# Layer 1 of a two-layer image kernel: another order of its steps on four engines, last taps in pairs, and v's DFT tiles multiplied on their way out of PSUM

## The chip, the cores and the metric

One core of one Trainium2 chip runs the whole program. The metric is device microseconds of one execution. The kernel before took 31204.06 us (median of 3 runs, 31194.20 to 31227.16).

## The reference, cut to what matters

The input is 8 images of 64 x 256 x 256 in float32. Layer 0 (convolutions, two attentions, group norms) is not touched by the change. Layer 1 normalises, makes q, k, v and a value with a 1x1 and a depthwise 3x3 convolution, takes 8x8 patch FFTs of q, k and v, and builds three inverse FFTs from their magnitudes and phases:

```python
hidden = jnp.einsum('bchw,oc->bohw', x, w_hidden)
hdw = lax.conv_general_dilated(hidden, w_dw, (1, 1), 'SAME', ...)      # 3x3, one filter per channel
q, k, v, v_value = jnp.split(hdw, 4, axis=1)                           # 76 channels each
qf, kf = rfft2(patch(q)), rfft2(patch(k))
vf = _replace_denormals(rfft2(patch(v)) * fft_param)
qk = _replace_denormals(qf * kf)
out1 = irfft2(|vf| * exp(i (arg qf - arg kf)))
out2 = irfft2(|qk| * exp(i arg vf))
out3 = irfft2(|qk| * exp(i (arg qf - arg kf)))
cat = concat(v_value * layernorm(out1), v_value * layernorm(out2), v_value * layernorm(out3))
return einsum('bchw,oc->bohw', cat, w_proj)                            # and x is added
```

## The kernel before, in words

The eight images run one after the other; each goes through layer 0 and then through 128 steps of layer 1 (`NSB`), loops of eight steps written out. A step handles four blocks of 16 x 8 pixels; four steps make one row of patches. All engines run the same step number m at about the same time, but on blocks of different age, and each engine's queue is strictly in the order in which its `layer1` writes it. Semaphores count finished work. The parts of a step are these, with the lines of the kernel before:

- PE (`layer1`, L640): `idft(m-3)` (L578, 12 passes; a float32 matmul is two), `conv(m)` (L589: four tiles of 128 pixels x 304 channels, each five matmuls; the first four contract 128 rows, the last one, L606, 64), `transpose_cat(m-4)` (L618), `dft(m)` (L608: six tiles c = 0 to 5, two each for q, k and v, in PSUM banks 2, 3, 4, 2, 3, 4, so c = 3 waits until c = 0 has left its bank) and `project(m-4)` (L631).
- ACT (L767): guards `over` of block m-1 (L776, L779), four evacuations of `conv` (L765), squares (L800, L802), squares of deviations of block m-3 (L795), evacuation of the transposes (L810), logarithm (L813), six copies of the DFT tiles into `spec` (L819), three small functions of the layer norm (L825 to L829), and `root` (L834). The copies into `spec` wait for `outs_done` of block m-2 (L816), since `spec` has two buffers.
- POOL (L875): three products with the value (L880, block m-3), the sum of squares `n2` (L887, block m-1), two sums of logarithms (L891, L893), and the product of v's two DFT tiles with the parameters (L897, block m).
- DVE (L1248): `normalise_rows` in three steps of four (L1244), `residual1(m-5)` (L1234), `spectra(m-2)` (L1173 to L1186; its last instruction raises `outs_done`), `deviations(m-3)` (L1198, L1200), `normalised(m-4)` (L1213 to L1223), `guard(m-1)` (L1149), `crossed(m-1)` (L1159, L1164, L1165; it waits for `idft` of block m-3, since `cross` has two buffers) and `variances(m-3)` (L1205, L1208).
- SP (L432 to L446) loads rows into one buffer `xraw`, and stores and loads `ostage`, all in one queue.

The waits that the prediction follows are these:

```python
# ACT, layer1
            if s >= 2:
                act.wait_ge(outs_done, b * NSB + m - 1)
# PE, dft
                if 6 * t + k >= 3:
                    pe.wait_ge(ft_done, b * USES + use(n, t, k) - 2)
# DVE, crossed
            if t >= 2:
                dve.wait_ge(idft_done, b * 3 * NSB + 3 * n - 3)
```

Of the kernel before, what the change touches and what calls it, by code (L numbers as in the profile page):

```python
# [22 lines left out]
HW = W // 2  # L23
# [5 lines left out]
E = 76  # L29
E4 = 4 * E  # L30
# [18 lines left out]
def build(nc, B, io, out):  # L49
    ctx = ExitStack()  # L50
    with ctx:
# [94 lines left out]
        n2 = carve(NF2, 3 * SBN).rearrange("p (a n) -> p a n", a=3)  # L146
        lnn = carve(NF2, 3 * SBN).rearrange("p (a n) -> p a n", a=3)
        lsum = carve(NF2, SBN)
        root = carve(NF2, SBN)
# [82 lines left out]
        vpar_done = sem("v_times_param")  # L232
# [104 lines left out]
        def _(sp):  # L337
# [12 lines left out]
            with sp.Fori(0, B) as b:  # L350
# [80 lines left out]

                load_rows(0)  # L432
                for k in range(2):
                    load_residual(k, k)
                sp.wait_ge(yp_done, b * PROWS + 1)
                load_rows(1)
                with sp.Fori(1, PROWS // 2) as i:
                    for k in range(2):

                        sp.wait_ge(yp_done, b * PROWS + i * 2 + k)  # L440
                        load_rows(i * 2 + k)
                        store_rows(i * 2 + (k - 2), k)
                        sp.wait_ge(st_sems[k], b * 512 + i * 32)
                        load_residual(i * 2 + k, k)
# [9 lines left out]
        def _(pe):  # L454
# [18 lines left out]
            with pe.Fori(0, B) as b:  # L473
# [115 lines left out]
                def conv(n, t, row):  # L589

                    k = (t // SBROW) % 2
                    if t % SBROW == 0:
                        pe.wait_ge(yp_done, b * PROWS + row + 1)
                    for q in range(BLK):
                        if 4 * t + q >= 2:
                            pe.wait_ge(hdw_done, b * 4 * NSB + 4 * n + (q - 1))
                        c0 = HW * (q // 2) + 32 * (t % SBROW) + 16 * (q % 2)
                        o = psum[:, q % 2, 0:E4]

                        def pixels(half, a, dx):  # L600
                            return ynorm[0:64 * half, k, a, c0 + dx:c0 + dx + 16, :].rearrange("p w r -> p (w r)")

                        for dx in range(3):
                            mm(o, pixels(2, 0, dx), WA[:, dx, :], start=(dx == 0), stop=False)  # L604
# [3 lines left out]
                def dft(n, t):  # L608

                    pe.wait_ge(hdw_done, b * 4 * NSB + 4 * n + 4)  # L610
                    for k in range(6):
                        if 6 * t + k >= 3:
                            pe.wait_ge(ft_done, b * USES + use(n, t, k) - 2)
# [728 lines left out]
```

## Time and profile before

| what | us |
|---|---|
| median of 3 runs | 31204.06 |
| the profiled execution's own time | 31272.32 |
| its span, first to last instruction | 31270.7 |
| PE matmul busy in the span | 27707.1 (89%) |
| DVE busy | 25719.3 (82%) |
| ACT busy | 16897.8 (54%) |
| POOL busy | 12122.9 (39%) |
| mean granted TensorE clock | 0.952 of full speed |

Times are microseconds from the span's start. A busy PE is not a PE at its peak, since the ends of matmuls are modelled; the distance between two starts is the firmer number. A timeline row is: start, duration, engine, line, operation, output and inputs, how many instructions are merged in it, and in brackets how long the engine was idle before it and what ended that. "arena" is one large SBUF tensor that holds all tiles of layer 1, so lines tell more than names.

### The profile page before, as it was taken

Reading aid. Unit: us, or ns where it says so; the run is one execution under the profiler, and the core shown is the slowest. Engines: PE = TensorE matmul, PEld = TensorE weight load, DVE = VectorE, ACT = ScalarE, POOL = GpSimd, SP = SyncE. Lnnn points to the kernel's source line nnn. Section 1 sums busy time; section 2 is a strip of 40 time slices with the busy share of each in tenths; the row PEclk is TensorE's granted clock in tenths of the full one; section 3 lists DMA queues with packets and bytes.
Section 4 is the critical chain, followed back from the end, with each engine's and each line's share of the span. In section 5 each row is a group of like instructions: output and inputs, shape, how many; then the busy total and the mean of one; then the engine's idle time right before and its main releaser. Section 6 shows DMA issues by size and latency. Waiting matters only on the chain.

```text
span 31270.7 us, 398411 instructions
## 1 busy us (share of the span) xinstructions
PE 27707.1 (89%) x108858; PEld 16166.8 (52%) x108858; DVE 25719.3 (82%) x38255; ACT 16897.8 (54%) x33368; POOL 12122.9 (39%) x8196
## 2 busy tenths in 40 slices
PE   7799987999879998799987999879998799987999
PEld 3455534555345554455544555445554455544555
DVE  7688876888778887788877888778887788877888
ACT  4455554555555555555554555545555555554555
POOL 1344413444134441344414444144441444414444
PEclk9899988999889998899988999989999899998999
DMA  1211112111121111211112111121111211112111
GB/s 25 67 37 37 34 23 67 36 37 34 25 69 37 35 32 24 69 37 37 31 24 69 37 37 31 24 69 37 37 31 23 70 36 37 33 22 70 37 37 31
DMA packets 1035091, 1236.21 MB, mean 40 GB/s; under 512 B 47658, under 2 KB 966806, under 8 KB 966934
## 3 DMA queue, kind: packets, MB, share of 16 engines
q1 hardware_dynamic: 1033623, 1222.66, 16.8%
q14 instruction: 1282, 10.50, 0.1%
q8 instruction: 186, 3.05, 0.0%
HBM read 951.54 MB, written 270.86 MB: 39 GB/s over the span
## 4 chain that ended last, share of the span: by engine, by line
issue 45%; PE 27%; POOL 18%; ACT 4%; DMA 3%; SPq 1%; DVE 1%; ACTq 1%; POOLq 1%; DVEq 0%
PE psum L604 9%; POOL arena L880 5%; POOL arena L887 5%; PE psum L606 4%; POOL arena L897 3%; PE psum L605 3%; PE psum L614 3%; PE psum L586 2%; DMA x_scratch<-arena 2%; POOL arena L893 2%; PE psum L636 2%; PE psum L587 2%; ACT arena L813 2%; POOL arena L891 2%; POOL arena L848 2%
## 5 line engine op out<-in xcount | busy, mean ns | idle before, releaser
L880 POOL TENSOR_TENSOR arena<-arena 128x304 f32<-128x304 f32 x3072 | 4271.3, 1415 | 9865.8 <-ACT arena L795 9865.8
L604 PE MATMUL psum<-WA,arena 128*128 128x304 f32 x24576 | 7294.8, 433 | 194.6 <-DVE arena L1244 194.6
L765 ACT ACTIVATE arena<-psum 128x304 f32<-128x304 f32 x4096 | 1737.6, 424 | 8637.7 <-PE psum L606 8637.7
L604 PEld LDWEIGHTS psum<-WA,arena 128*128 128x128 f32 x24576 | 4421.3, 190 | 2683.7 <-issue 1469.2
L1058 DVE SCALAR_TENSOR_TENSOR arena<-arena,tap_w 128x512 f32<-128x512 f32 x4096 | 3094.7, 756 | 145.4
L606 PE MATMUL psum<-WB,arena 64*128 64x304 f32 x8192 | 3180.3, 468 | 0.0
L605 PE MATMUL psum<-WB,arena 128*128 128x304 f32 x8192 | 2767.6, 419 | 0.0
L614 PE MATMUL psum<-arena,FI 128*80 128x304 f32 x6144 | 2138.3, 430 | 609.1 <-ACT arena L819 609.1
L848 POOL TENSOR_TENSOR arena<-arena 128x512 f32<-128x512 f32 x512 | 652.5, 1274 | 5122.7 <-ACT arena L703 5122.7
L819 ACT ACTIVATE arena<-psum 80x304 f32<-80x304 f32 x6144 | 2342.0, 415 | 407.9 <-PE psum L614 218.2
L1149 DVE SCALAR_TENSOR_TENSOR arena<-arena 80x1216 f32<-80x1216 f32 (+1 forms) x2048 | 2480.0, 1251 | 41.4 <-ACT arena L776 41.4
L887 POOL TENSOR_TENSOR arena<-arena 80x912 f32<-80x912 f32 x1024 | 2413.6, 2357 | 173.5 <-ACT arena L802 173.3
L1244 DVE TENSOR_SCALAR arena<-arena,cols 64x2048 f32<-64x2048 f32 (+1 forms) x768 | 1728.0, 2252 | 877.2 <-DMA arena<-x_scratch 868.9
L586 PE MATMUL psum<-arena,GR 80*128 80x304 f32 x6144 | 2209.0, 441 | 26.8 <-issue 26.8
L897 POOL TENSOR_TENSOR arena<-arena,param 80x608 f32<-80x608 f32 x1024 | 1831.6, 1789 | 931.1 <-ACT arena L819 930.6
L614 PE MATMUL psum<-arena,FR 128*80 128x304 f32 x6144 | 2115.5, 426 | 18.3 <-ACT arena L765 18.3
L587 PE MATMUL psum<-arena,GI 80*128 80x304 f32 x6144 | 2102.5, 424 | 0.0
L683 ACT ACTIVATE arena<-psum,cols 64x512 f32<-64x512 f32 (+1 forms) x3312 | 2078.3, 650 | 32.2
L606 PEld LDWEIGHTS psum<-WB,arena 64*128 64x128 f32 x8192 | 1206.7, 185 | 1688.5 <-issue 1688.5
L1159 DVE TENSOR_TENSOR arena<-arena 80x1216 f32<-80x1216 f32 x1024 | 2075.2, 2027 | 0.0
L479 PE MATMUL psum<-cols,consts 128*128 128x1 f32 x128 | 37.5, 362 | 2142.1 <-DVE cols L998 2084.8
L1234 DVE TENSOR_TENSOR arena<-arena,psum 128x256 f32<-128x256 f32 x1024 | 430.5, 420 | 1765.3 <-PE psum L636 1748.9
(162 smaller groups left out, 51735.8 us busy)
## 6 DMA issues: line engine op xcount, KB each, us to landing
arena<-x_scratch SPq DMA_DIRECT2D x1024, 512.0 KB, 8.2
arena<-in_x SPq DMA_DIRECT2D x512, 512.0 KB, 6.8
x_scratch<-arena SPq DMA_DIRECT2D x256, 512.0 KB, 6.9
arena<-x_scratch SPq DMA_DIRECT2D x512, 256.0 KB, 4.0
out<-arena SPq DMA_DIRECT2D x512, 256.0 KB, 3.3
arena<-band_scratch SPq DMA_DIRECT2D x8, 1344.0 KB, 6.3
band_scratch<-arena SPq DMA_DIRECT2D x1, 1344.0 KB, 4.8
x_scratch<-padrow SPq DMA_DIRECT2D x16, 64.0 KB, 2.0
```

Source lines behind the costliest of these rows:

```text
L586: mm(o, GR[:, :], z[:, 0, :], start=True, stop=False)
L587: mm(o, GI[:, :], z[:, 1, :], start=False, stop=True).then_inc(idft_done, 1)
L604: mm(o, pixels(2, 0, dx), WA[:, dx, :], start=(dx == 0), stop=False)
L605: mm(o, pixels(2, 1, 0), WB[:, 0, :], start=False, stop=False)
L606: mm(o, pixels(1, 1, 2), WB[0:64, 1, :], start=False, stop=True).then_inc(conv_done, 1)
L614: mm(psum[0:NF2, 2 + k % 3, 0:SBN], (FR, FI)[k % 2][:, :], hdw[:, t % 4, :, (k // 2) * E:(k // 2) * E + E], start=True, stop=True).then_in ...
L819: fn(spec[:, s % 2, c, :], psum[0:NF2, 2 + c % 3, 0:SBN], ACT.Copy).then_inc(ft_done, 1)
L880: last = tt(dev[:, (s - 3) % 2, j], dev[:, (s - 3) % 2, j], hdw[:, (s - 3) % 4, :, 3 * E:E4], ALU.mult)
L887: tt(n2[:, :, :], sv[:, :, 0, :], sv[:, :, 1, :], ALU.add).then_inc(n2_done, 1)
L897: tt(v, v, param[:, :].unsqueeze(1).to_broadcast([NF2, 2 * BLK, E]), ALU.mult).then_inc(vpar_done, 1)
L1058: i = v.scalar_tensor_tensor(o, rows, tap_w[:, k:k + 1], o, ALU.mult, ALU.add)
L1149: v.scalar_tensor_tensor(z, over[:, k0:k1, :].rearrange(flat), THR, z, ALU.subtract, ALU.min).then_inc(done, 1)
```

## The change

- DVE's order becomes: `normalise_rows`, `guard`, `crossed`, `deviations`, `residual1`, `normalised`, `spectra`, `variances`, and a new `v_times_param(m)`, which reads DFT tiles c = 4 and 5 from PSUM, multiplies by the parameters and writes `spec`.
- ACT copies only c = 0 to 3. Its order becomes: guards, both squares, value copy, squares of deviations, evacuations 0 and 1, logarithm, evacuations 2 and 3, root, transposes, copies of `spec`, layer norm.
- POOL's order becomes `n2`, two sums, three products; its product with the parameters is gone. `n2` and `root` get two buffers.
- PE does the four tiles of `conv` in two pairs. Banks are 0, 1, 4, 0 (before 0, 1, 0, 1). The last taps of a pair come one behind the other, one on rows 0 to 63 and one on rows 64 to 127 (the shifted copy of the pixels that `ynorm` holds there; `WB` gets the ninth tap on both halves).
- SP loads row j+1 where it loaded row j.

```diff
+        EMPTIED = 7 * NSB
+        conv_bank = (0, 1, 4, 0)
+        def tout(m, s, k):
+            return 7 * m - 12 + k if s < NSB else 7 * NSB - 12 + 3 * (m - NSB) + k
+        def out_(m, s, k):
+            return 4 * m + k if s < 4 else 7 * m - 9 + k
...
+                def turn(i, k, more):
+                    if more:
+                        sp.wait_ge(yp_done, b * PROWS + i * 2 + (k + 1))
+                        load_rows(i * 2 + (k + 1))
+                    store_rows(i * 2 + (k - 2), k)
+                    sp.wait_ge(st_sems[k], b * 512 + i * 32)
+                    load_residual(i * 2 + k, k)
...
+                    for h in range(2):
+                        q = 2 * pair + h
+                        o = psum[:, conv_bank[q], 0:E4]
+                        if q < 2 and t >= 1:
+                            pe.wait_ge(hdw_done, b * 4 * NSB + 4 * n - 2 * q)
+                        if q == 2 and t >= 1:
+                            pe.wait_ge(vft_done, b * 2 * NSB + 2 * n)
+                        if q == 3:
+                            pe.wait_ge(hdw_done, b * 4 * NSB + 4 * n + 1)
                         for dx in range(3):
+                            mm(o, pixels(q, slice(0, 128), 0, dx), WA[:, dx, :], start=(dx == 0), stop=False)
+                        mm(o, pixels(q, slice(0, 128), 1, 0), WB[:, 0, :], start=False, stop=False)
+                    for h in range(2):
+                        rows = slice(64 * h, 64 * h + 64)
+                        mm(psum[:, conv_bank[2 * pair + h], 0:E4], pixels(2 * pair + h, rows, 1, 2 - h), WB[rows, 1, :],
+                           start=False, stop=True).then_inc(conv_done, 1)
...
                     for k in range(6):
+                        if k < 3 and t >= 4:
+                            pe.wait_ge(ft_done, b * EMPTIED + tout(n, t, k) + 1)
...
+                        if k >= 3:
+                            pe.wait_ge(ft_done, b * EMPTIED + out_(n, t, k - 3) + 1)
...
                 def transpose_cat(n, t, m, s):
...
+                    pe.wait_ge(vft_done, b * 2 * NSB + (2 * m if s < NSB else 2 * NSB))
+                    pe.wait_ge(ft_done, b * EMPTIED + tout(m, s, 0))
+                    if s < NSB:
+                        pe.wait_ge(hdw_done, b * 4 * NSB + 4 * m + 3)
...
                         if s >= 2:
                             act.wait_ge(outs_done, b * NSB + m - 1)
-                        for c in range(6):
+                        for c in range(4):
...
-                        pool.wait_ge(ft_done, b * USES + use(m, s, 5) + 1)
-                        v = spec[:, s % 2, 4:6, :].rearrange("p a (b e) -> p (a b) e", e=E)
-                        tt(v, v, param[:, :].unsqueeze(1).to_broadcast([NF2, 2 * BLK, E]),
-                           ALU.mult).then_inc(vpar_done, 1)
...
+                def v_times_param(n, t):
+                    if t >= 2:
+                        dve.wait_ge(outs_done, b * NSB + n - 1)
+                    for c in (4, 5):
+                        dve.wait_ge(dft_done, b * USES + use(n, t, c) + 1)
+                        v.tensor_tensor(spec[:, t % 2, c, :].rearrange("p (b e) -> p b e", e=E),
+                                        psum[0:NF2, 2 + c % 3, 0:SBN].rearrange("p (b e) -> p b e", e=E),
+                                        param[:, :].unsqueeze(1).to_broadcast([NF2, BLK, E]),
+                                        ALU.mult).then_inc(vft_done, 1)
...
-                    if s >= 5:
-                        residual1(m - 5, s - 5, (m - 5) // 8 + 1 if isinstance(m, int) else g + (s % LBODY >= 5))
-                    if 2 <= s < NSB + 2:
-                        spectra(m - 2, s - 2)
-                    if 3 <= s < NSB + 3:
-                        deviations(m - 3, s - 3)
-                    if 4 <= s < NSB + 4:
-                        normalised(m - 4, s - 4)
                     if 1 <= s < NSB + 1:
                         guard(m - 1, s - 1)
                         crossed(m - 1, s - 1)
                     if 3 <= s < NSB + 3:
+                        deviations(m - 3, s - 3)
+                    if s >= 5:
+                        residual1(m - 5, s - 5, (m - 5) // 8 + 1 if isinstance(m, int) else g + (s % LBODY >= 5))
+                    if 4 <= s < NSB + 4:
+                        normalised(m - 4, s - 4)
+                    if 2 <= s < NSB + 2:
+                        spectra(m - 2, s - 2)
+                    if 3 <= s < NSB + 3:
                         variances(m - 3, s - 3)
+                    if s < NSB:
+                        v_times_param(m, s)
```

## Rows read from the trace of the kernel before

**Rows 1.** windows view, image 1, first L1205 to last: PE, PEld, DVE, ACT, POOL busy

```profile
5111.30:7873.90 2762.60, 2669.73 (x11018) 1592.65 (x11018) 2413.98 (x3377) 1546.14 (x3267) 1320.25 (x884) 0.99 0.15 34
```

**Rows 2.** windows view, same stretch, L1205 alone (one in each step)

```profile
5111.30:7873.90 2762.60, 139.17 (x128) 0.99 0.15 34
```

**Rows 3.** timeline of PE in one step of image 0

```profile
2499.85 1.80 PE L604 MATMUL psum<-WA,arena 128*128 128x304 f32 x6
...
2502.10 0.78 PE L606 MATMUL psum<-WB,arena 64*128 64x304 f32 x2
2502.80 1.80 PE L604 MATMUL psum<-WA,arena 128*128 128x304 f32 x6
...
2509.40 0.74 PE L614 MATMUL psum<-arena,FI 128*80 128x304 f32 x2 [0.54 <-ACT arena L819]
...
2511.09 1.66 PE L636 MATMUL psum<-arena,WP 128*64 128x256 f32 x12
2512.69 0.78 PE L586 MATMUL psum<-arena,GR 80*128 80x304 f32 x2
...
2515.35 0.68 PE L587 MATMUL psum<-arena,GI 80*128 80x304 f32 x2
```

**Rows 4.** timeline of ACT in the same step

```profile
2500.28 1.14 ACT L795 ACTIVATE arena<-arena 128x304 f32<-128x304 f32 x3
2502.91 0.42 ACT L765 ACTIVATE arena<-psum 128x304 f32<-128x304 f32 x1 [1.49 <-PE psum L606]
2503.23 1.20 ACT L800 ACTIVATE arena<-arena 80x1216 f32<-80x1216 f32 x1
2504.34 0.70 ACT L802 ACTIVATE arena<-arena 80x608 f32<-80x608 f32 x1
...
2508.08 0.96 ACT L813 ACTIVATE arena<-arena 80x912 f32<-80x912 f32 x1
2508.95 1.02 ACT L819 ACTIVATE arena<-psum 80x304 f32<-80x304 f32 x3
```

**Rows 5.** timeline of DVE, that step and the one ahead of it

```profile
2488.08 2.15 DVE L1244 TENSOR_SCALAR arena<-arena,cols 64x2048 f32<-64x2048 f32 x1
2491.00 0.42 DVE L1234 TENSOR_TENSOR arena<-arena,psum 128x256 f32<-128x256 f32 x1 [0.77 <-PE psum L636]
2491.34 1.22 DVE L1173 TENSOR_TENSOR arena<-arena 80x304 f32<-80x304 f32 x1
2492.48 0.46 DVE L1174 TENSOR_TENSOR arena<-arena 80x304 f32<-80x304 f32 x1
...
2496.10 0.46 DVE L1198 TENSOR_REDUCE arena<-psum 128x4 f32<-128x304 f32 x1
...
2498.77 0.16 DVE L1213 SCALAR_TENSOR_TENSOR arena<-arena 128x12 f32<-128x12 f32 x1
...
2500.33 2.74 DVE L1149 SCALAR_TENSOR_TENSOR arena<-arena 80x1216 f32<-80x1216 f32 x2
2503.00 2.05 DVE L1159 TENSOR_TENSOR arena<-arena 80x1216 f32<-80x1216 f32 x1
2505.08 0.98 DVE L1164 TENSOR_TENSOR arena<-arena 80x304 f32<-80x304 f32 x1
2505.99 2.39 DVE L1165 TENSOR_TENSOR arena<-arena 80x304 f32<-80x304 f32 x1
2508.30 1.09 DVE L1205 TENSOR_REDUCE arena<-arena 128x12 f32<-128x912 f32 x1
```

**Rows 6.** timeline of POOL, the same stretch

```profile
2490.75 1.48 POOL L897 TENSOR_TENSOR arena<-arena,param 80x608 f32<-80x608 f32 x1
2501.49 4.24 POOL L880 TENSOR_TENSOR arena<-arena 128x304 f32<-128x304 f32 x3 [9.27 <-ACT arena L795]
2505.70 2.35 POOL L887 TENSOR_TENSOR arena<-arena 80x912 f32<-80x912 f32 x1
```

**Rows 7.** groups by line and shape: the 1,216-element guard

```profile
L1149 DVE SCALAR_TENSOR_TENSOR arena<-arena 80x1216 f32<-80x1216 f32 x1024 | 1455.6, 1422 | 41.4 <-ACT arena L776 41.4
```

More of the change, by code:

```diff
@@ L434, in _ @@
                     load_residual(k, k)
-                sp.wait_ge(yp_done, b * PROWS + 1)
-                load_rows(1)
-                with sp.Fori(1, PROWS // 2) as i:
+                for j in (1, 2):
+                    sp.wait_ge(yp_done, b * PROWS + j)
+                    load_rows(j)
+                with sp.Fori(1, PROWS // 2 - 1) as i:
                     for k in range(2):
[L440 to L444, printed above, removed]
+                        turn(i, k, True)
+                for k in range(2):
+                    turn(PROWS // 2 - 1, k, k == 0)
                 for k in range(2):
@@ L587, in idft, with conv, pixels @@
                         mm(o, GI[:, :], z[:, 1, :], start=False, stop=True).then_inc(idft_done, 1)
-                def conv(n, t, row):
+                def conv(n, t, row, pair):
                     k = (t // SBROW) % 2
-                    if t % SBROW == 0:
+                    if t % SBROW == 0 and pair == 0:
                         pe.wait_ge(yp_done, b * PROWS + row + 1)
[L594 to L601, printed above, removed]
-                        for dx in range(3):
-                            mm(o, pixels(2, 0, dx), WA[:, dx, :], start=(dx == 0), stop=False)
-                        mm(o, pixels(2, 1, 0), WB[:, 0, :], start=False, stop=False)
-                        mm(o, pixels(1, 1, 2), WB[0:64, 1, :], start=False, stop=True).then_inc(conv_done, 1)
+                    def pixels(q, rows, a, dx):
+                        at = HW * (q // 2) + 32 * (t % SBROW) + 16 * (q % 2) + dx
+                        return ynorm[rows, k, a, at:at + 16, :].rearrange("p w r -> p (w r)")
+                    for h in range(2):
[7 more added lines that the diff above has]
+                            pe.wait_ge(hdw_done, b * 4 * NSB + 4 * n + 1)
+                        for dx in range(3):
+                            mm(o, pixels(q, slice(0, 128), 0, dx), WA[:, dx, :], start=(dx == 0), stop=False)
[4 more added lines that the diff above has]
+                           start=False, stop=True).then_inc(conv_done, 1)
@@ L796, in layer1 @@
                     if s < NSB:
+                        evacuate(m, s, 0)
+                        evacuate(m, s, 1)
+                    if new:
+                        act.wait_ge(n2_done, b * NSB + n + 1)
+                        fn(lnn[:, :, :], n2[:, k], ACT.Ln).then_inc(ln_done, 1)
+                    if s < NSB:
                         evacuate(m, s, 2)
+                        evacuate(m, s, 3)
                     if new:
-                        act.wait_ge(guard_qk, b * NSB + n + 1)
-                        fn(squares[:, 0:4, :], spec[:, k, 0:4, :], ACT.Square)
-                        act.wait_ge(guard_v, b * NSB + n + 1)
-                        fn(squares[:, 4:6, :], spec[:, k, 4:6, :], ACT.Square).then_inc(sq_done, 1)
-                    if s < NSB:
-                        evacuate(m, s, 3)
+                        act.wait_ge(lsum_done, b * NSB + n + 1)
+                        if t >= 2:
+                            act.wait_ge(ratio_done, b * NSB + n - 1)
+                        fn(root[:, k, :], lsum, ACT.Exp, scale=-0.5).then_inc(root_done, 1)
                     if s >= 4:
@@ L969, in _ @@
                                 wdb[64 * q:64 * q + 64, 6 + q, :], ALU.mult)
[L970 removed]
+            for q in range(2):
+                v.tensor_tensor(WB[64 * q:64 * q + 64, 1, :], whT[64 * q:64 * q + 64],
+                                wdb[64 * q:64 * q + 64, 8, :], ALU.mult)
             for matrix, factor in ((FR, -SCALE), (FI, -SCALE), (GR, SCALE ** -2), (GI, SCALE ** -2)):
```

68 lines of the change are left out of this document (31 added, 37 removed).

## The prediction

> **What bounds it now.** I read the windows view first, for layer 1 alone: every line that the change touches runs there, bar one set-up product. From an image's first L1205 to its last pass 2762.60 us [rows 1], and L1205 starts 128 times [rows 2], so a step takes 2762.60 / 127 = 21.75 us, and eight images hold 1,024 steps. PE is busy for 97% of that stretch, DVE for 87%, at a granted clock of 0.99 [rows 1]. Next the timelines of one step. PE runs through, apart from 0.54 us ahead of DFT tile 3, where it waits for an ACT copy [rows 3]; DVE waits 0.77 us for `project` ahead of L1234 [rows 5]. So PE sets the pace, and DVE is close behind. Last I read why DVE is that close. A 304-element product takes 0.46 us (L1174), but L1164 took 0.98; the 1,216-element product L1159 took 2.05, though a guard of that size takes 1.42 [rows 5, 7]; in both cases POOL was in its own products [rows 6]. Each short POOL product costs a two-input DVE instruction 0.52 to 0.63 us. L1165 took 2.39, 1.93 over its price, until just after L887 had ended (2508.05 against 2508.38) [rows 5, 6]. L1200 and L1234, with one input in PSUM, never meet this; L1234 took its 0.42 [rows 5].
>
> The Trainium skill (SBUF — State Buffer, section "Who interferes with whom") says that DVE with two SBUF inputs and GpSimd lock each other out, and that the loser blocks for the whole instruction. The rows agree on who blocks, and differ on the price: less than a POOL instruction's whole length, as its start still overlaps.
>
> **The parts.** *Paired taps.* A tile takes 2.95 us from L604 to L604 [rows 3]. A pass costs 0.26 (the ten of `idft` from 2512.69 to 2515.35 take 0.266 each with one slow start [rows 3]), so the last tap with the changes of mode around it is worth 2.95 - 8 x 0.26 = 0.87. A pair saves between 0.35 (the mode changes alone: 0.87 less two passes) and 0.87 (both taps side by side); the trace has no pair on two row halves. The nearest row is L636, whose 12 passes of 256 columns on two column halves take 1.60 us to L586's start [rows 3], against 12 x 0.22 = 2.6 one by one, so I take 0.87: 1.74 a step, at least 0.70. The transposes now wait for evacuation 2, an estimated 0.6 (the end of the last pass, a copy of 0.42 [rows 4], two hand-overs), and the 0.54 wait should go, as L813 leaves the place between the transposes and the copies. PE alone would need 21.75 - 0.54 - 1.74 + 0.60 = 20.1, or 21.1 with the lesser saving.
>
> *ACT and POOL lose work* (two copies; L897, 1.48 [rows 6]). Neither is the bound, so this alone is worth nothing.
>
> *DVE gains two PSUM products*, each of L1174's size (0.46) and with one input in PSUM, as L1234. Bounds: 0.34 each (L1234 to the next start, a smaller tile), and 0.98 (L1164, held up by POOL). I take 0.47, since L1234 ran beside POOL's L897 in its 0.42 [rows 5, 6].
>
> *SP and rows.* Four loads per row are issued a step earlier, ahead of a store and its wait; the store had waited for a later DVE step anyway. Two steps of lead cover the transfer: no cost, no gain. If that cover went, a wait would return on L1244, which has 0.44 us to give (below).
>
> *The new orders are the term that decides.* ACT's copies into `spec` still wait for `spectra(m-2)`. Before, that ran early in DVE's step; now it is DVE's last big part. Behind the copies stand DFT tiles 3 to 5, `project` and the next `idft` on PE, and `crossed` on DVE waits for that `idft`; `spectra` stands behind `crossed`. So a ring closes once a step. From E, the end of `spectra`, in us:
>
> - wait and copy 0 until PE starts tile 3: 0.04 + 0.45 (2508.95 to 2509.40) [rows 3, 4]: E + 0.49
> - tile 3 to `project`: 1.69; to `idft`: 1.60; to the end of L587's last pair: 3.34 (2512.69 to 2516.03) [rows 3]; hand-over 0.05: E + 7.17
> - L1159: 1.42 [rows 7]: E + 8.59
> - L887 takes its turn. It asks at about E + 8.06: tile 5 is done at E + 2.2, its product at 2.7; L1244 2.15 makes 4.8; the guard 1.42 makes 6.2; the squares 0.04 + 1.11 + 0.70 [rows 4, 5]. The lock is free at 8.59 and held 2.0 (2508.05 less 2506.06, where L1164 ends) [rows 5, 6]: E + 10.59
> - L1164 0.33 after the lock (2508.05 to 2508.38 was L1165's), L1165 0.31 to the next start (0.47 less twice the 0.08 by which L1173 starts before L1234 ends): E + 11.23 [rows 5]
> - `deviations` 2.67 (2496.10 to 2498.77), `residual1` 0.34, `normalised` 1.56 (2498.77 to 2500.33) [rows 5]: E + 15.80
> - `spectra`: 3.62 from L1174 to L1198 [rows 5] plus 0.38 for an L1173 that nothing holds up (0.46 - 0.08) and 0.08 to the very end, 4.08 uncontended; with five POOL products against it, 5 x 0.57 = 2.85: E + 22.73
>
> Why all five collide: when `deviations` ends, ACT still has one square (0.45), two evacuations (0.32 apart) and the logarithm (0.96) ahead of it [rows 4], some 2.0 us, and DVE reaches `spectra` after 0.34 + 1.56 = 1.90. POOL's two sums and three products follow without a gap, and `spectra` still has six instructions.
>
> A step is then 22.73 us, 0.98 more than now. DVE's own queue makes no longer ring: tile 5's product (E + 2.7), L1244 and guards reach L1159 at E + 6.73, 0.44 early; in the fourth step, without rows, `over` and the guards are in time too. PE, with 20.1 to 21.1 of its own, would idle 1.6 to 2.6 us, mostly ahead of tile 3, so the paired taps, at 0.70 or at 1.74, and the shorter DFT wait buy nothing. Sum: 0.98 x 1,024 = 1,004 us over the profiled execution's 31272.32, which is 68 above the median; against the median, 31204 + 1,004 = 32,208, told as 32,210. Bounds from the rows: 0.52 to 0.63 for each short collision is -0.25 or +0.30 a step, 1.93 or 2.0 for L887 -0.07, hand-overs +-0.2; so 22.2 to 23.2 a step, 31,670 to 32,690. L1205 itself moves nothing: 1.12 us [rows 5] lie beside the ring.
>
> **Rivals.**
> - *POOL and DVE miss each other; PE sets the pace.* If the five short products fall on `deviations`, L1205 or the new PSUM products, the ring is 22.73 - 2.85 = 19.9, and PE's 20.1 to 21.1 decides: 1.65 to 0.65 a step less, so 29,510 to 30,540. For it: 4.9 us of DVE work per step locks nothing. Against it: the 2.0 against 1.9 above. It wins where the logarithm ends some 4 us later. Chance 0.16.
> - *The ring is slack.* If `idft` comes before `crossed` needs it (a copy earlier than I read, a shorter PE stretch), DVE's own sum remains: 16.8 uncontended (2.67, 0.34, 1.56 and 4.0 as above; estimates, instructions less their overlaps, for L1244 2.0, guards 2.04, `crossed` 2.22, `variances` 1.2, new products 0.8) plus 1.83 and 2.85 of blocking, 21.5; the fourth step, without L1244 but waiting for ACT's guard, about 20.8. Mean 21.3, 0.43 less than now: 30,760; with a few tenths of the waits left, no change. Chance 0.12, a third of it within 0.2%.
> - *Slower still.* Each POOL product might block DVE for its whole length, say 0.82 instead of 0.57, and L887 for 2.35: 1.6 more a step, 33,850. The rows of L1164 and L1165 speak against it. Chance 0.06. The page of the Trainium skill named above (SBUF — State Buffer) states it so.
> - *The last taps don't run side by side.* PE would lose 1.0 of its 2.6 idle us; the forecast holds.
>
> **How the numbers follow.** The forecast has 0.66. Faster collects the first rival and two thirds of the second, 0.24; within 0.2% (about what a measurement of this kernel can tell from no change) 0.04; slower 0.66 + 0.06, 0.72. The range reaches from 30,760, the second rival, to 33,000, the forecast's upper bound with a little of the third; it leaves out the first rival and most of the third. Beside it, the likeliest case alone: 31,670 to 32,690.
>
> **What would show it.** In the changed profile: steps of 22.2 to 23.2 us; PE idle 1.5 us or more at DFT tile 3, released by ACT's copy, which in turn was released by DVE's last multiply of `spectra`; DVE idle some 0.4 us ahead of the large product of `crossed`, released by PE's `idft`; instructions of `spectra` at 0.9 to 1.3 us instead of 0.46 to 0.78, and the second or third part of `crossed` at 2.3; a pair of last taps in one tap's time. Steps below 21.5, or POOL's products beside `deviations`, would prove me wrong.

## The result, and the profile after

The changed kernel takes 33372.94 us (median of 4 runs, 33359.93 to 33379.74) against 31214.0 of the kernel before beside it: a ratio of 1.0692, 95% interval 1.0673 to 1.071. Slower was right. The size was not: +2,159 us instead of +1,004, past the range's end of 33,000.

The page of the changed kernel: busy time by engine, the instruction queue q8, and four groups (line, engine, operation | busy, mean ns | idle before, releaser).

```profile
PE 27164.6 (81%) x108858; PEld 16148.0 (48%) x108858; DVE 27154.4 (81%) x40304; ACT 16221.1 (49%) x31320; POOL 9349.7 (28%) x7172
...
q8 instruction: 1158, 18.97, 0.3%
...
L646 PE MATMUL psum<-arena,FI 128*80 128x304 f32 x6144 | 2373.3, 471 | 1676.7 <-ACT arena L857 1674.9
...
L601 PE MATMUL psum<-arena,GR 80*128 80x304 f32 x6144 | 2371.1, 470 | 534.1 <-issue 532.5
L1189 DVE TENSOR_TENSOR arena<-arena 80x1216 f32<-80x1216 f32 x1024 | 1644.3, 1606 | 1409.3 <-PE psum L602 1400.7
...
L857 ACT ACTIVATE arena<-psum 80x304 f32<-80x304 f32 x4096 | 1508.0, 416 | 2330.0 <-DVE arena L1216 2030.9
```

Read the last column. PE waits 1,675 us ahead of DFT tiles for ACT's copies (L857), the copies wait 2,031 us for the last multiply of `spectra` (L1216), and `crossed` (L1189) waits 1,401 us for the inverse DFT (L602). That is the ring that was forecast, each wait at its place. But L601 waits 532 us for "issue", which is no wait for another engine, and q8 brought 1,158 packets where the kernel before had 186: neither is in the prediction.

The windows view of the same stretch as [rows 1], with the same columns (PE, PEld, DVE, ACT, POOL busy, clock):

```profile
5373.78:8396.79 3023.01, 2604.16 (x11012) 1589.05 (x11009) 2581.72 (x3626) 1462.71 (x3016) 975.09 (x759) 0.95 0.14 32
```

3023.01 / 127 = 23.80 us a step, 2.05 more than before; times 1,024 that is 2.10 ms, nearly the whole difference of 2.16. The clock went from 0.99 to 0.95. Now an undisturbed step, on PE and on DVE (answers to [rows 3, 5]):

```profile
10512.93 0.78 PE L630 MATMUL psum<-WB,arena 64*128 64x304 f32 x4
10513.65 1.80 PE L625 MATMUL psum<-WA,arena 128*128 128x304 f32 x6
...
10522.56 0.68 PE L646 MATMUL psum<-arena,FR 128*80 128x304 f32 x2
10525.14 0.74 PE L646 MATMUL psum<-arena,FI 128*80 128x304 f32 x2 [1.91 <-ACT arena L857]
...
10526.83 1.66 PE L671 MATMUL psum<-arena,WP 128*64 128x256 f32 x12
10528.43 0.78 PE L601 MATMUL psum<-arena,GR 80*128 80x304 f32 x2
```

```profile
10499.64 2.00 DVE L1216 SCALAR_TENSOR_TENSOR arena<-arena 80x608 f32<-80x608 f32 x2
...
10508.95 1.42 DVE L1189 TENSOR_TENSOR arena<-arena 80x1216 f32<-80x1216 f32 x1 [0.38 <-PE psum L602]
10510.40 2.29 DVE L1194 TENSOR_TENSOR arena<-arena 80x304 f32<-80x304 f32 x1
...
10513.00 0.46 DVE L1238 TENSOR_REDUCE arena<-psum 128x4 f32<-128x304 f32 x1
...
10517.56 0.47 DVE L1203 TENSOR_TENSOR arena<-arena 80x304 f32<-80x304 f32 x1
10517.94 1.10 DVE L1204 TENSOR_TENSOR arena<-arena 80x304 f32<-80x304 f32 x1
10518.96 1.14 DVE L1206 TENSOR_TENSOR arena<-arena 80x304 f32<-80x304 f32 x1
10520.14 0.99 DVE L1208 TENSOR_TENSOR arena<-arena 80x304 f32<-80x304 f32 x1
10521.16 1.30 DVE L1210 SCALAR_TENSOR_TENSOR arena<-arena 80x608 f32<-80x608 f32 x1
10522.50 2.00 DVE L1216 SCALAR_TENSOR_TENSOR arena<-arena 80x608 f32<-80x608 f32 x2
```

From one end of L1216 (10501.64) to the next (10524.50) is 22.86 us; 22.73 was forecast. So the ring explains 1.1 of the 2.05 us. The other steps hold the rest. In the middle of the images, about one step in five takes 24 to 25 us, and every eighth, where the loop of eight steps returns, 29 to 31. The first four rows show PE in a step of 24.5, the rows below them PE at a loop return:

```profile
2706.49 0.74 PE L646 MATMUL psum<-arena,FI 128*80 128x304 f32 x2 [2.06 <-ACT arena L857]
2707.07 0.79 PE L646 MATMUL psum<-arena,FR 128*80 128x304 f32 x2
2707.66 1.22 PE L646 MATMUL psum<-arena,FI 128*80 128x304 f32 x2
2708.81 2.63 PE L671 MATMUL psum<-arena,WP 128*64 128x256 f32 x12
...
10573.17 2.60 PE L671 MATMUL psum<-arena,WP 128*64 128x256 f32 x12
10579.90 1.17 PE L601 MATMUL psum<-arena,GR 80*128 80x304 f32 x2 [4.13 <-issue]
10580.87 1.22 PE L602 MATMUL psum<-arena,GI 80*128 80x304 f32 x2
...
10585.94 3.15 PE L625 MATMUL psum<-WA,arena 128*128 128x304 f32 x6
```

After the idle 2.06 us, a DFT tile takes 1.22 us instead of 0.68, and the projection 2.63 instead of 1.66: half clock, 1.2 GHz in place of 2.4. Over the trace the clock fell to that level 552 times (88 before) and stayed there 5,394 us (3,015). At the loop's return PE is idle for 4.13 us with no engine to wait for, and the inverse DFT behind it runs at half clock as well. At each of the 112 returns q8 loads four packets of 16 KB within some 10 us, the first two at most 1.5 us apart; in straight code and later in the loop it loads one for every 256 PE instructions or so (median of the intervals). By that spacing it is the queue that brings PE its instructions.

### The profile page after: what moved, and what is told of

It reads as the page before. It is cut to its first block, busy times and chain, and to the rows that moved or that the text cites. A ratio compares the mean times of both kernels' runs of the same rounds, so it can differ in the third digit from the quotient of the medians.

```text
span 33358.1 us, 401548 instructions
## 1 busy us (share of the span) xinstructions
PE 27164.6 (81%) x108858; PEld 16148.0 (48%) x108858; DVE 27154.4 (81%) x40304; ACT 16221.1 (49%) x31320; POOL 9349.7 (28%) x7172
## 3 DMA queue, kind: packets, MB, share of 16 engines
q8 instruction: 1158, 18.97, 0.3%
## 4 chain that ended last, share of the span: by engine, by line
DVE 34%; issue 32%; PE 27%; DMA 2%; ACT 2%; POOL 2%; SPq 1%; ACTq 0%; DVEq 0%; POOLq 0%
PE psum L646 7%; PE psum L601 6%; PE psum L671 5%; PE psum L602 5%; DVE arena L1189 5%; DVE arena L1238 4%; DVE arena L1210 4%; DVE arena L1263 4%; DVE arena L1206 3%; DVE arena L1208 3%; DVE arena L1204 3%; DVE arena L1216 3%; DMA x_scratch<-arena 2%; PE psum L625 2%; POOL arena L881 1%
## 5 line engine op out<-in xcount | busy, mean ns | idle before, releaser
L915 POOL TENSOR_TENSOR arena<-arena 80x912 f32<-80x912 f32 x1024 | 2439.4, 2382 | 10421.7 <-ACT arena L821 10421.7
L831 ACT ACTIVATE arena<-arena 128x304 f32<-128x304 f32 x3072 | 1402.4, 457 | 5607.7 <-DVE arena L1240 5607.7
L646 PE MATMUL psum<-arena,FI 128*80 128x304 f32 x6144 | 2373.3, 471 | 1676.7 <-ACT arena L857 1674.9
L925 POOL TENSOR_TENSOR arena<-arena 128x304 f32<-128x304 f32 x3072 | 3568.2, 1185 | 201.6 <-ACT arena L831 201.6
L601 PE MATMUL psum<-arena,GR 80*128 80x304 f32 x6144 | 2371.1, 470 | 534.1 <-issue 532.5
L1189 DVE TENSOR_TENSOR arena<-arena 80x1216 f32<-80x1216 f32 x1024 | 1644.3, 1606 | 1409.3 <-PE psum L602 1400.7
L919 POOL TENSOR_TENSOR arena<-arena 80x304 f32<-80x304 f32 x1024 | 980.1, 957 | 6342.1 <-ACT arena L837 6342.1
L857 ACT ACTIVATE arena<-psum 80x304 f32<-80x304 f32 x4096 | 1508.0, 416 | 2330.0 <-DVE arena L1216 2030.9
L1179 DVE SCALAR_TENSOR_TENSOR arena<-arena 80x1216 f32<-80x1216 f32 (+1 forms) x2048 | 2163.3, 1095 | 510.6 <-ACT arena L813 502.8
L602 PE MATMUL psum<-arena,GI 80*128 80x304 f32 x6144 | 2282.2, 456 | 0.0
L646 PE MATMUL psum<-arena,FR 128*80 128x304 f32 x6144 | 2256.0, 451 | 28.1 <-ACT arena L802 28.1
L646 PEld LDWEIGHTS psum<-arena,FI 128*80 128x80 f32 x6144 | 849.7, 159 | 2759.0 <-ACT arena L857 2175.2
L662 PE MATMUL psum<-consts,arena 128*128 128x128 f32 (+1 forms) x12288 | 1607.0, 282 | 666.1 <-ACT arena L802 503.4
L1216 DVE SCALAR_TENSOR_TENSOR arena<-arena 80x608 f32<-80x608 f32 x2048 | 2093.1, 1059 | 53.1 <-DVE arena L1210 21.6
L819 ACT ACTIVATE arena<-arena 80x1216 f32<-80x1216 f32 x1024 | 1246.7, 1217 | 1769.0 <-DVE arena L1179 1769.0
```

What stands on the lines that cost most here:

```text
L601: mm(o, GR[:, :], z[:, 0, :], start=True, stop=False)
L602: mm(o, GI[:, :], z[:, 1, :], start=False, stop=True).then_inc(idft_done, 1)
L646: mm(psum[0:NF2, 2 + k % 3, 0:SBN], (FR, FI)[k % 2][:, :], hdw[:, t % 4, :, (k // 2) * E:(k // 2) * E + E], start=True, stop=True).then_in ...
L915: tt(n2[:, t % 2], sv[:, :, 0, :], sv[:, :, 1, :], ALU.add).then_inc(n2_done, 1)
L925: last = tt(dev[:, (s - 3) % 2, j], dev[:, (s - 3) % 2, j], hdw[:, (s - 3) % 4, :, 3 * E:E4], ALU.mult)
L1179: v.scalar_tensor_tensor(z, over[:, k0:k1, :].rearrange(flat), THR, z, ALU.subtract, ALU.min).then_inc(done, 1)
```

## The experiments

**1. Is the ring real?** One wait of ACT names another semaphore: `spec` may be refilled when `crossed` has read it, not only when `spectra` is done.

```diff
-                            act.wait_ge(outs_done, b * NSB + m - 1)
+                            act.wait_ge(prod_done, b * NSB + m - 1)
```

> The changed kernel, but ACT's copies of DFT tiles 0 to 3 wait for the products of crossed(m-2) instead of the end of spectra(m-2): tiles 0 to 3 of spec are last read there, and tiles 4 and 5, which spectra reads, are written by DVE itself. Theory (a ring through spectra, copy, tiles 3 to 5, project, idft, crossed sets the step, 22.85 us in the steps without another disturbance): the ring opens, PE's wait of 1.9 us ahead of tile 3 goes, DVE's own queue with POOL's collisions decides at 21.3 to 21.6 us a step, and the time falls from 33370 to 31500 to 32200, depending on how much of the stall at the loop's return stays. Rival (the ring isn't the bound; DVE with its collisions is): the wait goes and the step stays at 22.8 to 24, 33000 to 33400.

Measured 32220.09 us, ratio 1.0323 [1.0306, 1.034], 3.7 points below the changed kernel, just above the expected range; the median step is 22.13 us and not 21.3 to 21.6. In ordinary steps DFT tile 3 no longer waits, `crossed` no longer waits for PE, and VectorE is full. PE's idle time moved to the fourth tap set. The timeline of PE (the second row is tile 3), then of DVE:

```profile
10379.35 1.80 PE L625 MATMUL psum<-WA,arena 128*128 128x304 f32 x6 [1.74 <-ACT arena L802]
...
10385.83 0.68 PE L646 MATMUL psum<-arena,FI 128*80 128x304 f32 x2
```

```profile
10391.73 2.12 DVE L1179 SCALAR_TENSOR_TENSOR arena<-arena 80x1216 f32<-80x1216 f32 x2
10393.77 1.41 DVE L1189 TENSOR_TENSOR arena<-arena 80x1216 f32<-80x1216 f32 x1
10395.22 2.40 DVE L1194 TENSOR_TENSOR arena<-arena 80x304 f32<-80x304 f32 x1
```

The ring closed over that wait. The loop returns stayed at 29.5 us in the median (30.0 in the changed kernel, both from one start of `deviations` to the next), with 1,158 packets, so they belong to something else.

**2. The stall at the loop's return: first thoughts.** PE's body holds more wait instructions than before. Two tries: fewer waits in the changed kernel, and more in the kernel before.

```diff
-                        if k < 3 and t >= 4:
-                            pe.wait_ge(ft_done, b * EMPTIED + tout(n, t, k) + 1)
+                        if k == 0 and t >= 4:
+                            pe.wait_ge(ft_done, b * EMPTIED + tout(n, t, 2) + 1)
```

> The changed kernel, but PE waits once ahead of DFT tile 0 for all three copies of the transposes instead of once for each tile: two waits fewer in each of the eight steps of PE's loop. Theory (every eighth step is 29 to 30 us because PE's loop has become longer than what stays loaded, so that its code comes again by the instruction queue at every return, about ten 16 KB packets a round): the packets of that queue fall from 1158 to about the 186 of before, the long steps become 23 to 24 us, and the time falls by 600 to 900 us to about 32600. Rival (the stall at the return has to do with the ring or with what PE waits for): packets and time stay within 0.3% of 33370, or the time rises since tile 0 starts later.

```diff
 # kernel before, dft
-                    pe.wait_ge(hdw_done, b * 4 * NSB + 4 * n + 4)
+                    for _ in range(6):
+                        pe.wait_ge(hdw_done, b * 4 * NSB + 4 * n + 4)
```

> The kernel before, with the wait ahead of the first DFT tile written six times instead of once (always met at once after the first): only PE's code gets longer. Theory (code length): the packets of the second instruction queue rise from 186 to 1000 to 1300, a gap of about 4 us appears in PE at each return of the loop, every eighth step is 4 to 7 us longer, and the time rises by 500 to 900 us to about 31900. Rival (the stall comes with the new order alone): packets stay near 186 and the time within 0.3% of 31214.

One wait instead of three: 32396.4 us, ratio 1.0378 [1.0361, 1.0396], 150 packets; loop returns take 24.2 us. That is more than the expected gain, since the clock came back too, as two timeline rows of PE and then the windows row of image 1 show:

```profile
10402.80 0.74 PE L646 MATMUL psum<-arena,FR 128*80 128x304 f32 x2 [0.77 <-ACT arena L851]
...
10405.50 0.74 PE L646 MATMUL psum<-arena,FI 128*80 128x304 f32 x2 [0.94 <-ACT arena L857]
```

```profile
5235.72:8145.58 2909.86, 2512.95 (x11012) 1540.33 (x11008) 2631.79 (x3625) 1459.78 (x3016) 963.01 (x759) 0.99 0.14 32
```

The same idle time now lies in two pieces of under 1 us, and the clock fell 94 times. The step is 2909.86 / 127 = 22.91: the ring alone. The longer loop of the kernel before did nothing: 31213.58 us, ratio 1.000 [0.999, 1.001], 150 packets, although its waits came out as three more instructions a step, which makes its body as long as the changed kernel's (1,565 instructions from return to return). Length as such was not the cause.

**3. The clock by itself.** Three matmuls into a PSUM bank that the next convolution overwrites stand ahead of tile 3's wait; they compute nothing that is used.

```diff
+                        if k == 3:
+                            for _ in range(3):
+                                mm(psum[0:NF2, 0, 0:SBN], FR[:, :], hdw[:, t % 4, :, 0:E], start=True, stop=True)
                         if k >= 3:
                             pe.wait_ge(ft_done, b * EMPTIED + out_(n, t, k - 3) + 1)
```

> The changed kernel, with three extra DFT matmuls (six passes, 1.54 us) into the free bank 0 ahead of PE's wait for DFT tile 3, where PE is idle for 1.9 us; their result is overwritten. Theory (the idle time makes the granted clock fall to half, so that tiles 4 and 5 and project take 2.3 and 2.6 us instead of 1.7 and 1.6 in the steps of 24.5 us): most of the steps of 24.5 us become 22.9, the time at the lower clock falls from 5394 us towards the 3015 of before, and the time falls by 150 to 400 us although PE does more. Rival (those passes are slow for another reason): the steps of 24.5 us stay, and the time stays or rises.

Measured 32444.75 us, ratio 1.0395 [1.0378, 1.0412]: more work on PE, and 3 points faster. PE's timeline shows the filler in the gap (L646 here, tile 3 is L649); the clock fell 94 times:

```profile
10282.69 1.70 PE L646 MATMUL psum<-arena,FR 128*80 128x304 f32 x6
10284.75 0.74 PE L649 MATMUL psum<-arena,FI 128*80 128x304 f32 x2 [0.37 <-ACT arena L860]
```

It gained more than the clock was expected to give, since the stall at the loop's return went with it (150 packets). That left two explanations for the stall: PE's idle time, which both cures had removed, or the place of the code, which both had moved.

**4. Place or idle time?** A body of 1,565 instructions (counted between two returns) is 6.1 packets long and lies over seven or eight of them, by where it begins. Satisfied waits ahead of the loop, where PE waits for layer 1's statistics anyway, move it and leave the loop and its idle time alone.

```diff
+                for _ in range(103):
+                    pe.wait_ge(sar_done, b * UNITS + UNITS)
                 pe.wait_ge(ln_ready, b + 1)
```

> The changed kernel with 103 satisfied waits on TensorE ahead of its eight-step loop, where TensorE waits for layer 1's statistics anyway; the loop itself is untouched. In the changed kernel TensorE's instruction queue loads four 16 KB packets at once at every loop return and one more every 256 or so instructions; a body of 1,566 instructions is 6.1 packets long, and lies over seven or eight of them by where it begins. Theory (place): eight don't stay loaded, seven do; of the kernels run so far the body of the changed kernel and of the one with ACT's earlier copies reaches into an eighth by a little, that with three more matmuls a step and that with two waits less a step doesn't. About 100 instructions ahead move the loop's begin past a packet's edge: the queue's packets fall from 1,158 to about 150, the eighth step from 29.6 to about 24.5 us, the time by about 600 us to 32,650 to 32,850 us; the steps in between, and the clock's falls in them, stay. Rival (length or number of waits): packets stay at 1,158 or more, no time gained. Rival (TensorE's idle time of 2 us ahead of tile 3 lets the loaded code go, since the two kernels without the stall also had no such idle time): packets stay at 1,158, no time gained.

> The same with 259 waits in place of 103: about one whole packet of instructions. Theory (place): the loop lies against the packets as it did without them, so the stall is back: some 1,150 packets, the eighth step at 29 to 30 us, the time within 100 us of the changed kernel's 33,370 us. If only the way in had changed (a longer stretch ahead of the loop), it would stay without the stall at about 32,750 us, as the kernel with 103.

Two waits came out as one instruction: the trace holds 51 and 129 more an image, not 100 and 256. With 51: 32866.03 us, 1.052 [1.0502, 1.0538], some 16 us above the expected range. With 129: 32857.92 us, 1.0519 [1.0501, 1.0536]. Both have 150 packets and loop returns of about 24.2 us, and the idle time ahead of tile 3, 1.9 us in the median, is still there, so idle time is not what makes PE lose its code. The second was meant to bring the stall back and, at half the shift, did not. So once more with 515, which the trace shows as 257 instructions an image, one whole packet:

> The changed kernel with 515 satisfied waits ahead of TensorE's eight-step loop. Two such waits came out as one instruction (103 as 51 and 259 as 129 an image), so this is the shift by about 256 instructions, one whole packet, that the kernel with 259 was meant to be. Theory (place against the packets): the loop lies against them as in the changed kernel, and the stall is back: some 1,150 packets, the eighth step at 29 to 30 us, within 150 us of 33,370 us. Rival (any longer way into the loop takes the stall away, or the place matters in another way): some 150 packets and 32,820 to 32,900 us, as with 51 and 129 instructions.

```profile
q8 instruction: 1166, 19.10, 0.3%
```

Measured 33414.62 us, 1.0705 [1.0687, 1.0722]: the stall is back, with returns of 30.1 us in the median. (The row is the instruction queue's, from the page.) Shown, then: the stall depends on where the loop begins in PE's code; it is there with 0 and 257 instructions more ahead of it and gone with 51 and 129. A period of one packet fits these four. That the limit is seven packets against eight fits the length, but was not tried by itself.

The Trainium skill (Runtime: NRT & Kernel Launch, section "Instruction fetch mechanics") says that PE keeps 2,048 instructions, refilled in blocks of 256, and that a jump to code outside the loaded window, which it puts at two pages, forces a load before execution goes on. The packets' spacing agrees on 256. On the window the runs differ: bodies of six packets returned without a load in the kernels with 150 packets. By the 2,048 eight blocks are kept, so that a body over eight leaves no room for the next one ahead; that is an estimate, and no run here shows the eighth block as such.

Two kernels below with the PE code of experiment 2 lost their code in 13 scattered returns (267 packets), and the kernel before did in 4 of its 112 (186 packets, 36 more than the 150), so the place isn't everything near the limit. What decides those is open.

**5. v's tiles.** The part that gave the change its name, undone inside the new orders: two more ACT copies and POOL's pass back, VectorE's two products gone. The base is the kernel with one wait (1.0378).

```diff
+                        for c in (4, 5):
+                            act.wait_ge(dft_done, b * USES + use(m, s, c) + 1)
+                            fn(spec[:, s % 2, c, :], psum[0:NF2, 2 + c % 3, 0:SBN], ACT.Copy).then_inc(vft_done, 1)
...
+                        pool.wait_ge(vft_done, b * 2 * NSB + 2 * m + 2)
+                        v = spec[:, s % 2, 4:6, :].rearrange("p a (b e) -> p (a b) e", e=E)
+                        tt(v, v, param[:, :].unsqueeze(1).to_broadcast([NF2, 2 * BLK, E]), ALU.mult).then_inc(vpar_done, 1)
...
-                        v_times_param(m, s)
```

> The changed kernel with one wait for the transposes (32,396 us, steps of 22.86 us, no stall at the loop's return), and v's two tiles leaving PSUM as before: an ACT copy each, and POOL's pass over both behind its three products. Tells what the title's part is worth inside the new orders. Theory: the ring (spectra, ACT's copies, tiles 3 to 5, projection, inverse DFT, crossed) doesn't pass through the two products on VectorE, which stand in the 0.4 us or more that VectorE waits for the inverse DFT, so taking them off VectorE gains nothing; POOL's pass of about 2.35 us lies beside the row chunk and the guard, and v's half of the guard waits for it: no change to 1.1 us more a step, 32,400 to 33,500 us. Rival (VectorE's 0.94 us are on the path): 21.9 us a step, 31,400 to 31,600 us.

Measured 32526.3 us, 1.0419 [1.0401, 1.0436], 0.4 points above its base. From VectorE's timeline:

```profile
10280.22 2.15 DVE L1294 TENSOR_SCALAR arena<-arena,cols 64x2048 f32<-64x2048 f32 x1
10283.88 2.12 DVE L1189 SCALAR_TENSOR_TENSOR arena<-arena 80x1216 f32<-80x1216 f32 x2 [1.51 <-ACT arena L814]
10286.39 1.42 DVE L1199 TENSOR_TENSOR arena<-arena 80x1216 f32<-80x1216 f32 x1 [0.39 <-PE psum L603]
```

Without the products VectorE has 1.51 us of idle time ahead of the guard, and still 0.39 ahead of `crossed`: the ordinary step stays at 22.85. The ring passes v by. Moving v's tiles was worth a little (a return takes 25.3 instead of 24.2 us without it); the new orders cost the time.

**6. Can the new orders be faster than before?** First both cures together, the edits of experiments 1 and 2:

> The changed kernel with two edits together: ACT's copies of the DFT tiles wait for the products of the spectra's rows two blocks back instead of the whole of spectra (opens the ring), and TensorE waits once for all three copies of the transposes (1 wait in place of 3; took the stall at the loop's return away by itself). Theory: VectorE, with five operations that POOL lengthens, binds at about 22.1 us a step as with the first edit alone, and the stall of some 5.5 us in each of 112 loop returns is gone: 31,450 to 31,750 us, still slower than before. Rival (ring still closes over another wait, 22.85): 32,300 to 32,400 us. Rival (TensorE binds once the stall is gone, below 21.5 a step): under 31,000 us.

Measured 31557.35 us, 1.0101 [1.0084, 1.0118], inside the expected range: VectorE has next to no idle time left in a step of some 22 us, and POOL still lengthens `spectra`. So POOL's three products go one step later, ahead of its two sums:

```diff
+                    if 4 <= s < NSB + 4:
+                        pool.wait_ge(dsq_done, b * 3 * NSB + 3 * m - 9)
+                        for j in range(3):
+                            last = tt(dev[:, s % 2, j], dev[:, s % 2, j], hdw[:, s % 4, :, 3 * E:E4], ALU.mult)
+                        last.then_inc(vv_done, 1)
...
```

> The kernel before this one, and POOL's three products of the deviations moved one step later and ahead of the two sums, so that they run beside VectorE's deviations (which read PSUM) and not beside spectra (two operands in SBUF). Theory (POOL's hold on VectorE in spectra is what makes VectorE bind): VectorE's three large operations of spectra fall from 0.99, 1.31 and 2.00 us towards 0.47, 0.85 and 1.7, some 1.3 us a step; step 20.7 to 21.1 us, 30,000 to 30,600 us, 2 to 4% faster than before. Rival (ACT's first copy of the convolution now waits for the products, and TensorE for it): step 21.5 to 22.1, 31,000 to 31,700 us. Rival (the products hold something else up for as long, the normalisation ahead of all): no change against the kernel before this one.

A clear miss: 33419.98 us, 1.0699 [1.0681, 1.0717]. `spectra` did lose three of its five collisions (its last three operations took 0.47, 0.79 and 1.49 us), but the products ran straight behind `n2` (L915) and hit `crossed`, whose second part took 3.07 and third 1.09 us. The timelines of VectorE and of POOL:

```profile
10578.64 3.07 DVE L1195 TENSOR_TENSOR arena<-arena 80x304 f32<-80x304 f32 x1
10581.63 1.09 DVE L1196 TENSOR_TENSOR arena<-arena 80x304 f32<-80x304 f32 x1
```

```profile
10578.42 2.17 POOL L915 TENSOR_TENSOR arena<-arena 80x912 f32<-80x912 f32 x1 [12.14 <-ACT arena L821]
10580.56 2.86 POOL L919 TENSOR_TENSOR arena<-arena 128x304 f32<-128x304 f32 x3
```

`deviations` come later by that, then ACT's copy of the first tap set, then PE's fourth (idle 2.04 us in the median), and the clock fell 507 times. The place was wrong, not the idea: the products are now held until `crossed` is done.

```diff
+                        if s < NSB + 1:
+                            pool.wait_ge(cross_done, b * NSB + n + 1)
                         pool.wait_ge(dsq_done, b * 3 * NSB + 3 * m - 9)
```

> The kernel with ACT's earlier copies and one wait (31,557 us), and POOL's three products one step later, held back until VectorE's crossed is done, so that they lie beside deviations (which read PSUM) and neither beside crossed, as in the last try, nor beside spectra. Theory (it was the place of the products that cost the last try: they lengthened crossed to 3.07 and 1.09 us, so that deviations, ACT's copies of the convolution and TensorE came 2 us later): crossed back at 2.4 and 0.46, spectra's last three operations at 0.47, 0.79 and 1.49 as in the last try, VectorE some 1.4 us shorter a step; the next ring (v's products, row chunk, guard, crossed, deviations, ACT's copies, TensorE's fourth tap set to tile 5) about 21.0 us; 30,000 to 30,600 us, 2 to 4% faster than before. Rival (deviations are lengthened by the products too, or the products still hold up ACT's copies): 31,200 us or more.

Measured 31231.6 us, 1.0004 [0.9994, 1.0014]. Seven points better than the last try, but not the 2 to 4% expected: the step is 21.68, not 21.0. `crossed` and `spectra` are as short as hoped, and `deviations` are not lengthened; the rest is in two idle times, VectorE's ahead of v's product and PE's ahead of tile 0 (timelines of the two):

```profile
10112.77 0.98 DVE L1229 TENSOR_TENSOR arena<-psum,param 80x304 f32<-80x304 f32 x2 [1.12 <-PE psum L646]
```

```profile
10109.94 0.74 PE L646 MATMUL psum<-arena,FR 128*80 128x304 f32 x2 [0.77 <-ACT arena L851]
```

So v's products go behind the row chunk (VectorE had stood waiting for tile 5 with the row chunk queued behind), PE gets its three waits back, and 103 waits ahead of the loop take care of the place:

```diff
                     if 1 <= s < NSB + 1:
+                        v_times_param(m - 1, s - 1)
                         guard(m - 1, s - 1)
...
-                    if s < NSB:
-                        v_times_param(m, s)
```

> From the kernel with the products behind crossed (31,232 us, the same as before; its ring of 21.68 us runs over v's products, for which VectorE idles 1.1 us until tile 5 is done, the row chunk, guard, crossed, deviations, ACT's copies and TensorE's fourth tap set to tile 5): v's two products moved behind the row chunk, to the head of VectorE's next step; TensorE waits for the three copies of the transposes one by one again (it idled 0.77 us ahead of tile 0 with one wait); and 103 waits ahead of TensorE's loop against the stall at its return. Theory: VectorE's 1.1 us of idle time and most of the 0.77 us leave the ring; step 20.5 to 20.9 us where TensorE's own 20.1 us begin to bind, 30,000 to 30,700 us, 2 to 4% faster than before, with some 150 packets. Rival (ACT's copy of v's half for the guard now comes later and the guard with it, by as much as VectorE gains): 31,100 to 31,300 us. Rival (the stall returns in spite of the waits): 600 us more than either.

Measured 30406.19 us, 0.9737 [0.9724, 0.9751]: 2.6% faster than the kernel before, 9% faster than the changed one, with 150 packets. Its windows row of image 1, and DVE, without the idle time ahead of v's product:

```profile
4988.83:7653.06 2664.23, 2470.47 (x11008) 1545.19 (x11008) 2422.89 (x3625) 1494.22 (x3014) 878.87 (x759) 0.99 0.15 35
```

```profile
9668.40 2.16 DVE L1289 TENSOR_SCALAR arena<-arena,cols 64x2048 f32<-64x2048 f32 x1
9670.38 0.84 DVE L1231 TENSOR_TENSOR arena<-psum,param 80x304 f32<-80x304 f32 x2
9671.15 2.11 DVE L1184 SCALAR_TENSOR_TENSOR arena<-arena 80x1216 f32<-80x1216 f32 x2
```

2664.23 / 127 = 20.98 us a step, 20.72 without the loop's returns.

## Why the prediction was right on the sign and short on the size

**The ring was right, nearly to the tenth.** From E, the end of `spectra`, by the rows of the undisturbed step:

| part | forecast | measured |
|---|---|---|
| PE starts tile 3 | 0.49 | 0.64 |
| `crossed` starts | 7.17 | 7.31 |
| `deviations` start | 11.23 | 11.36 |
| `spectra` start | 15.80 | 15.92 |
| end of `spectra` | 22.73 | 22.86 |

All 0.13 us of the miss arise at the first hand-over. `spectra` takes 6.94 us (6.93 forecast). The five collisions cost 2.85 in all: L1204 1.10 and L1206 1.14 against 0.46, and some 0.51 each on L1208, L1210 and L1216, against what these took when the products were moved (0.47, 0.79, 1.49). POOL's own instructions take longer, 0.93 for a sum and 3.46 for the three products, so a collision costs less than POOL's whole instruction. The third rival, with a collision as long as the whole POOL instruction, would have added 1.6 us to each step; no row shows that. On who blocks whom the Trainium skill (SBUF — State Buffer, section "Who interferes with whom") says that a VectorE instruction with at most one input in SBUF, outside its 2-port modes, does not contend with POOL. A later run agrees: in the kernel with the products behind `crossed` (experiment 6) the multiply of `deviations`, which reads PSUM, took 470 to 473 ns in all 3,072 cases, 3,000 of them while POOL was busy. v's product took the same, 470 to 473 ns, in all 2,048 cases of the changed kernel, but it never met POOL there and tells nothing of this.

**The paired taps were right and worth nothing, as told.** A pair takes 0.72 us to the next start (10512.93 to 10513.65), one tap's time [rows 3]. Two tiles now take 4.90 (10508.75 to 10513.65) instead of 5.90, so a pair saves 1.0 where 0.87 was taken. PE's step without its idle time is 22.86 - 1.91 - 0.64 - 0.51 = 19.8 us, a little under the 20.1 forecast; it idles 3.06 instead of 1.6 to 2.6.

**SP's rows:** the wait of VectorE's row chunk for its DMA fell from 868.9 us in 244 places to 132.7 in 8. The prediction did not see that wait and told no gain. PE set the pace then and the ring does now, so it should have bought nothing; no run took this part alone.

**What failed is the step from the ring to the sum**, "0.98 x 1,024 = 1,004 us". It took every step to be the undisturbed one, and PE's idle time to cost only its length. In ratios: 1.0378 is left with the ring alone; PE's fallen clock adds 1.4 points (1.052 less 1.0378), and the stall at the loop's return 1.7 (1.0692 less 1.052). The sum and its bounds put both at nothing, without a reason; with the ring alone the time is 32396, and 32210 was forecast (22.91 us a step, 22.73 forecast). The clock could have been asked about: the prediction itself put 1.6 to 2.6 us of idle time on PE in each step, and took durations from a kernel where PE idled 0.54 us [rows 3]. The stall stood in the trace of before as well, rarely: in 4 of its 112 loop returns PE waited 3.3 to 3.7 us for "issue" ahead of the inverse DFT, each time behind two packets of q8 within 0.4 us. This is PE at the first of them, in the kernel before:

```profile
2173.38 1.66 PE L636 MATMUL psum<-arena,WP 128*64 128x256 f32 x12
2178.66 0.52 PE L586 MATMUL psum<-arena,GR 80*128 80x304 f32 x1 [3.62 <-issue]
```

So a PE loop that is fetched again at every return could have been a rival with a price; that these returns would become all 112 could not be read there.

The other rivals fell as argued: POOL and VectorE did not miss each other, and the ring was not slack. The last kernel of the experiments reaches the first rival's 29,510 to 30,540 by arranging most of that: POOL's three products no longer meet `spectra`, and the ring is open.

## What to carry to other kernels

A wait that frees a buffer should name the last reader of that buffer: one over-strict wait here closed a ring, and opening it was worth 2.8 points without the stall (1.0378 to 1.0101) and 3.7 with it (1.0692 to 1.0323). When a ring gives PE idle time in each step, price the clock with it, and split or fill the idle time. Before believing a change in a loop of about 1,600 PE instructions, compare the packets of PE's instruction queue: 51 instructions ahead of the loop moved the time by 1.7 points without touching the loop.

## What the runs showed of the hardware that was not expected

- In the changed kernel 888 idle times of PE ahead of tile 3 (those over 0.8 us; median 1.90) were followed by the 1.2 GHz level 355 times; 982 of 0.95 us in the median, in the kernel with one wait, never. With and without a fall they differ little in length (mean 1.92 and 1.84 us): of those from 1.90 to 1.91 us, 304 were followed by a fall and 281 were not, so their length alone does not decide.
- Added PE work can shorten the time: 6 more passes a step brought 3.0 points. By the kernels with 51 and 129 instructions more, 1.7 of them are the stall, which went with the changed code, and the rest is the clock.
- The same loop runs 1.7 points slower or not by where it begins in PE's code: 51 and 129 instructions ahead of it took the stall away, 257 brought it back.
